# Node stage of a graph kernel: gates from tanh, inverse roots on GpSimd, and the feed-forward's two products interleaved

## What was changed

The sigmoid is replaced: ScalarE takes tanh of half the argument and VectorE multiplies by 0.5 and adds 0.5. Square root on ScalarE and reciprocal on VectorE are replaced by two instructions on GpSimd, an addition of 1e-5 and a power of -0.5, each on 128x5; the division by the width moves into the squares. One dummy activation at the start of each layer and one ahead of each node stage ask for the Exp and Gelu tables. TensorE alternates `expand` of group i with `contract` of group i-1 product by product, and turns the rows of group i+1 in the middle of the keys of group i-1. ScalarE takes the gate of group i+2 in the middle of group i's eight Gelus. VectorE does `attended` of group i+1 between the statistics of group i and its scaling, and the addition of the feed-forward after the scaling. The last store of each table is split in two.

```diff
 HALF = GW // 2
 BIG = 1.0e30
 ROUNDS = 4
+STORES = [(BW * i, BW * (i + 1)) for i in range(NI - 1)] + [(NB - BW, NB - 2), (NB - 2, NB)]
+NS = len(STORES)
 START = (RING - 1) * NG + 1
...
-                    sp.wait_ge(a_ev, START + NB * l + BW * (i + 1))
-                    sp.dma_start(kv_table[i * GW:(i + 1) * GW, :].rearrange("(b p) k -> p b k", p=P),
-                                 kvst[:, i * BW:(i + 1) * BW, :]).then_inc(tab_out, 16)
+                for first, end in STORES:
+                    sp.wait_ge(a_ev, START + NB * l + end)
+                    sp.dma_start(kv_table[first * P:end * P, :].rearrange("(b p) k -> p b k", p=P),
+                                 kvst[:, first:end, :]).then_inc(tab_out, 16)
...
+            for first, end in STORES[:NI - 1] + [(NB - BW, NB - 1), (NB - 1, NB)]:
+                sp.wait_ge(pair_s, START + 2 * (end // BW) + (end % BW > 0))
+                sp.wait_ge(dst_ps, START + -(-end // BW))
+                sp.dma_start(src_table[first * P:end * P, :].rearrange("(b p) k -> p b k", p=P),
+                             kvst[:, first:end, 0:HID]).then_inc(tab_out, 16)
...
+            def root(sums, out, nth):
+
+                pool.wait_ge(rooted, START + nth)
+                pool.tensor_tensor(guarded[:, :], sums, eps[:, :], ALU.add).then_inc(guard_set, 1)
+                pool.wait_ge(guard_set, START + nth + 1)
+                pool.tensor_tensor(out, guarded[:, :], half_power[:, :], ALU.pow).then_inc(rooted, 1)
+
+            def row_root(l, i, last):
+                pool.wait_ge(sums_ready, START + NI * l + i + 1)
+                root(st[5][:, :], st[6][:, :], nth_root(l, "row", i, last))
+
+            def x_root_of(i):
+                pool.wait_ge(x_sums, START + i + 1)
+                root(st[1][:, :], x_root[:, :], nth_root(L - 1, "x", i, True))
+
             def gather_rest(l, table, width):
                 for k in range(REM):
                     gather_chunk(k, turn_of(l, FULL, k), l, table, width, min(CH, PLACES - (RING * FULL + k) * CH))
 
-            with pool.Fori(0, L) as l:
+            def gather_layer(l):
                 with pool.Fori(0, FULL) as i:
                     for k in range(RING):
                         gather_chunk(k, turn_of(l, i, k), l, kv_table, KVW)
                 gather_rest(l, kv_table, KVW)
...
+            with pool.Fori(0, L - 1) as l:
+                gather_layer(l)
+                for i in range(NI):
+                    row_root(l, i, False)
+            gather_layer(L - 1)
+            for what, i in LAST_ROOTS:
+                if what == "row":
+                    row_root(L - 1, i, True)
+                else:
+                    x_root_of(i)
             with pool.Fori(0, FULL) as i:
                 for k in range(RING):
                     gather_chunk(k, turn_of(L, i, k), L, src_table, HID)
             gather_rest(L, src_table, HID)
+            for nth, (i, m) in enumerate(ASKED):
+                pool.wait_ge(var_ready, START + nth + 1)
+                root(var_of[2 * i + m], inv_of[2 * i + m], (L + 1) * NI + nth)
...
-            def deviation(out, width, sums=st[5]):
-
-                return act.activation(out[:, :], sums[:, :], ACT.Sqrt, bias=eps[:, 0:1], scale=1.0 / width)
+            def table_of(function, nth):
+
+                act.wait_ge(seeded, START + nth)
+                act.activation(table_seed[:, 1:2], table_seed[:, 0:1], function).then_inc(seeded, 1)
...
                 act.wait_ge(act_req, START + NI * l + i + 1)
-                act.activation(beta[:, i * BW:(i + 1) * BW], logit[:, 2, i * BW:(i + 1) * BW], ACT.Sigmoid).then_inc(act_ans, 1)
-
-            def deviations(l, i):
-                act.wait_ge(sums_ready, START + NI * l + i + 1)
-                deviation(st[3], HID).then_inc(deviations_ready, 1)
-
-            def x_deviations(i):
-                act.wait_ge(x_sums, START + i + 1)
-                deviation(x_dev, 64, st[1]).then_inc(x_devs, 1)
+                act.activation(beta[:, i * BW:(i + 1) * BW], logit[:, 2, i * BW:(i + 1) * BW], ACT.Tanh, scale=0.5).then_inc(act_ans, 1)
...
                 for k in range(8):
                     f, s = k // 2, k % 2
+                    if k == 4 and i + 2 < NI:
+                        gate(l, i + 2)
                     act.wait_ge(ffn_ps, START + 8 * (NI * l + i) + k + 1)
                     act.activation(g1[i % 2][:, f, s * HALF:(s + 1) * HALF], bank[2 + k % 2][:, 0:HALF], ACT.Gelu,
                                    bias=cols[:, f:f + 1]).then_inc(ffn_act, 1)
...
                 act.wait_ge(ld_layer, 64 * (l + 1))
+                table_of(ACT.Gelu, 2 * l + 1)
                 gate(l, 0)
-                deviations(l, 0)
                 gate(l, 1)
-                normed(l, 0)
-                feed(l, 0)
-                deviations(l, 1)
-                gate(l, 2)
-                gate(l, 3)
-                normed(l, 1)
-                feed(l, 1)
-                for i in range(2, NI):
-                    if last:
-                        x_deviations(i - 2)
-                    deviations(l, i)
-                    if i == NI - 2:
-                        gate(l, NI - 1)
+                for i in range(NI):
+                    if last and i > 2:
+                        turned_x(i - 3)
+                        sources(i - 3)
                     normed(l, i)
                     feed(l, i)
-                    if last:
-                        turned_x(i - 2)
-                        sources(i - 2)
                 if last:
-                    for i in (NI - 2, NI - 1):
-                        x_deviations(i)
+                    for i in range(NI - 3, NI):
                         turned_x(i)
                         sources(i)
...
-            def deviations_of(*asked):
-                for i, m in asked:
-                    act.wait_ge(var_ready, START + ASKED.index((i, m)) + 1)
-                    act.activation(dev_of[2 * i + m], var_of[2 * i + m], ACT.Sqrt, bias=eps[:, 0:1], scale=1.0 / 64)\
-                        .then_inc(var_ans, 1)
-
             act.wait_ge(flag_ps, START + 1)
             act.copy(flagT, bank[4][0:NB, 0:P]).then_inc(flag_out, 1)
-            means_turned(0)
-            activated(0)
-            means_turned(1)
-            activated(1)
-            means_turned(2)
-            deviations_of((0, 0))
-            activated(2)
-            means_turned(3)
-            deviations_of((1, 0), (0, 1))
-            activated(3)
-            means_turned(4)
-            deviations_of((2, 0), (1, 1))
-            activated(4)
-            deviations_of((3, 0), (2, 1), (3, 1), (4, 0), (4, 1))
+            for i in range(NI):
+                means_turned(i)
+                activated(i)
...
-            def expand(l, i):
+            def expand(l, i, k):
+                f, s = k // 2, k % 2
+                pe.wait_ge(t_out, START + 2 * (NI * l + i) + 2)
+                pe.wait_ge(ffn_act, START + 8 * NI * l + max(8 * i + k - 1, 0))
+                pe.matmul(bank[2 + k % 2][:, 0:HALF], w_1[:, f * HID:(f + 1) * HID],
+                          zT[i % 2][:, s * HALF:(s + 1) * HALF], start=True, stop=True).then_inc(ffn_ps, 1)
+
+            def contract(l, i, k):
+                s, f = k // 4, k % 4
                 r = NI * l + i
-                pe.wait_ge(t_out, START + 2 * r + 2)
-                for k in range(8):
-                    f, s = k // 2, k % 2
-                    pe.wait_ge(ffn_act, START + 8 * NI * l + max(8 * i + k - 1, 0))
-                    pe.matmul(bank[2 + k % 2][:, 0:HALF], w_1[:, f * HID:(f + 1) * HID],
-                              zT[i % 2][:, s * HALF:(s + 1) * HALF], start=True, stop=True).then_inc(ffn_ps, 1)
-
-            def contract(l, i, between=None):
-                r = NI * l + i
-                for s in range(2):
-                    pe.wait_ge(h_new, START + 2 * r)
-                    for f in range(4):
-                        pe.wait_ge(ffn_act, START + 8 * r + 2 * f + s + 1)
-                        mm = pe.matmul(bank[5 + s][:, 0:HALF], w_2[:, f, :], g1[i % 2][:, f, s * HALF:(s + 1) * HALF],
-                                       start=(f == 0), stop=(f == 3))
-                        if s == 1 and f == 1 and between is not None:
-                            between()
+                pe.wait_ge(h_new, START + 2 * r)
+                pe.wait_ge(ffn_act, START + 8 * r + 2 * f + s + 1)
+                mm = pe.matmul(bank[5 + s][:, 0:HALF], w_2[:, f, :], g1[i % 2][:, f, s * HALF:(s + 1) * HALF],
+                               start=(f == 0), stop=(f == 3))
+                if f == 3:
                     mm.then_inc(f2_ps, 1)
 
...
             def finish_group(l, i, last):
                 if not last:
+                    pe.wait_ge(h_new, START + 2 * NI * l + 2 * i + 1)
+                    keys(l + 1, i, range(2))
+                    if i + 2 < NI:
+                        turn_rows(l, i + 2, last)
```

(102 more changed lines are left out.)

## The computation

```python
def _transformer_conv(h, src, dst, ...):
    q = (h @ Wq.T + bq)[dst]; k = (h @ Wk.T + bk)[src]; v = (h @ Wv.T + bv)[src]
    ex = jnp.exp(alpha - amax[dst])            # alpha: q.k of every edge and head
    out = segment_sum(ex / denom[dst] * v)     # 8 heads of 16
    x_r = h @ Ws.T + bs
    beta = jax.nn.sigmoid(jnp.concatenate([out, x_r, out - x_r], axis=-1) @ Wbeta.T)
    return beta * x_r + (1.0 - beta) * out
for i in range(4):
    res = h
    h = _transformer_conv(h, ...)
    h = _layer_norm(h + res, ln_g[i], ln_b[i])              # rsqrt(v + 1e-5)
    h = gelu(h @ W1[i].T + b1[i]) @ W2[i].T + b2[i] + h     # 128 -> 512 -> 128
x = _layernorm(x + h @ Wo.T + bo)
msg = silu([x[src], x[dst], rbf] @ mw1 + mb1) @ mw2 + mb2
agg = segment_sum(msg, dst) / count
out = _layer_norm(silu([x, agg] @ uw1 + ub1) @ uw2 + ub2)
x = _layernorm(x + out)
```

## The kernel as it stood

| what | value |
|---|---|
| measured time, median of 3 runs | 5785.04 us (5784.23 to 5785.56) |
| the profiled execution | 5785.7 us, span 5783.9 us |
| busy in the span: PE, DVE, ACT, POOL | 76%, 71%, 48%, 66% |
| POOL waiting for the stores of the key and value table | 384.1 us in 3 waits |
| node stage between layers 0 and 1: first VectorE instruction to the last store's landing | 1152.98 to 1243.28 us |
| there, one `attended` on VectorE | 3.1 us (1162.54 to 1165.67) |
| there, `differences` and `mixed` on VectorE | 5.3 us (1155.91 to 1161.22) |
| there, the keys of one group | 3.2 us |
| the last layer's node stage, to the landing of the last store | 4563.49 to 4667.85 us |
| after the last product of the kernel | 5760.5 to the span's end, 5783.9 us |
| the last square root of the kernel: ScalarE, then VectorE's reciprocal | 0.30 and 0.19 us |

### One profiled run, no edit

The page is one execution under the profiler, slowest core; times in us unless marked ns, Lnnn a source line. Parts: engine busy times, 40 slices in busy tenths (PEclk is TensorE's granted clock), DMA queues, the critical chain, the costliest instruction groups (busy, mean ns, idle before and its releaser), DMA issues.

```text
span 5783.9 us, 106855 instructions
## 1 busy us (share of the span) xinstructions
PE 4382.3 (76%) x23108; PEld 3550.6 (61%) x23109; DVE 4118.7 (71%) x11259; ACT 2801.1 (48%) x6459; POOL 3830.0 (66%) x4041
## 2 busy tenths in 40 slices
PE   4677777777777777777777777877777777777777
PEld 2566666646666665566666655666666566666665
DVE  6787877768877777687777776777777744444444
ACT  0455555545555554455555554555555544444442
POOL 3677777537777774377777735777777257777771
PEclk7777777787777776877777778777777788888886
DMA  5344444324444442344444423444444122222220
GB/s 139 105 110 110 110 110 110 82 72 110 109 110 109 109 109 71 86 110 110 110 109 110 109 60 96 110 109 109 110 109 109 37 59 61 60 60 60 60 60 21
DMA packets 266929, 536.13 MB, mean 93 GB/s; under 512 B 116236, under 2 KB 148416, under 8 KB 266236
## 3 DMA queue, kind: packets, MB, share of 16 engines
q0 software_dynamic: 180992, 490.24, 32.1%
q1 hardware_dynamic: 78627, 35.76, 2.5%
q10 hardware_dynamic: 6936, 6.69, 0.3%
HBM read 512.29 MB, written 18.02 MB: 92 GB/s over the span
## 4 chain that ended last, share of the span: by engine, by line
POOL 49%; issue 23%; PE 11%; DVE 9%; ACT 3%; DVEq 2%; POOLq 1%; DMA 1%; SPq 0%; ACTq 0%
POOL slots L473 49%; PE bank L735 3%; DVE acc L1131 2%; PE bank L753 2%; PE bank L894 1%; DVEq L303 1%; PE bank L903 1%; ACT oh L506 1%; PE bank L862 1%; DMA slots<-flat_rst 1%; PE bank L774 1%; PE bank L801 0%; ACT slots L621 0%; DVE slots L1083 0%; POOLq L470 0%
## 5 line engine op out<-in xcount | busy, mean ns | idle before, releaser
L473 POOL DMA_INDIRECT slots<-kv_table,idx x3224 | 3060.8, 949 | 1419.9 <-issue 977.8
L753 PE MATMUL bank<-slots,oh 128*128 128x136 f32 (+1 forms) x8160 | 1529.2, 336 | 324.1 <-DVE acc L1131 319.0
L735 PE MATMUL bank<-qs,ohT 128*128 x8160 | 1655.4, 349 | 107.3 <-ACT ohT L498 38.7
L753 PEld LDWEIGHTS bank<-slots,oh 128*128 128x128 f32 x8160 | 1341.3, 237 | 450.2 <-DVE acc L1131 405.9
L735 PEld LDWEIGHTS bank<-qs,ohT 128*128 128x128 f32 x8160 | 1404.6, 250 | 308.5 <-issue 286.5
L1131 DVE TENSOR_TENSOR acc<-acc,bank 128x136 f32 (+1 forms) x4080 | 1188.3, 291 | 545.9 <-PE bank L753 192.8
L498 ACT ACTIVATE ohT<-bank,miss 128x512 f32<-128x512 f32 x1020 | 684.9, 683 | 1204.4 <-PE bank L727 1203.6
L473 POOL DMA_INDIRECT slots<-src_table,idx x806 | 762.3, 946 | 385.8 <-issue 245.3
L506 ACT ACTIVATE oh<-iota,rel_e 128x128 f32<-128x128 f32 x3200 | 972.9, 388 | 0.0
L1146 DVE TENSOR_TENSOR slots<-slots,bank 128x512 f32<-128x512 f32 x816 | 557.5, 683 | 72.3 <-DMA slots<-kv_table,idx 66.8
L1221 DVE TENSOR_TENSOR slots<-slots,bank 128x544 f32<-128x544 f32 x816 | 582.7, 715 | 13.0 <-PE bank L801 2.7
(11 more groups left out here) (237 smaller groups left out, 3897.8 us busy)
## 6 DMA issues: line engine op xcount, KB each, us to landing
slots<-kv_table,idx POOLq DMA_INDIRECT x3224
kv_table<-slots SPq DMA_DIRECT2D x20, 660.0 KB, 3.4
slots<-src_table,idx POOLq DMA_INDIRECT x806
resets<-flat_len ACTq DMA_DIRECT2D x51, 128.0 KB
idx<-src_e SPq DMA_DIRECT2D x255, 8.0 KB
terms<-flat_rel SPq DMA_DIRECT2D x255, 12.0 KB
w<-in_w SPq DMA_DIRECT2D x8, 256.0 KB, 5.2
resets<-flat_rst SPq DMA_DIRECT2D x1, 1632.0 KB
```

What stands on the lines that cost most here:

```text
L473: pool.indirect_dma_start(slots[:, k, t, 0:width], None, table, bass.IndirectOffsetOnAxis(ap=idx[:, k, t:t + 1], axis=0))\
L735: mm = pe.matmul(o, ohT[:, j % 2, t, :], qs[:, blocks[j * G + t], 0:HID], start=True, stop=basis is None)
L753: mm = pe.matmul(bank[6 + part % 2][:, o:o + width], oh[:, k % 2, t, :], slots[:, k, t, HID:HID + width], start=True, stop=True)
```

## Expected

Between layers, the chain of VectorE's work, gate and products was taken to set the group periods. Savings of 12 us there and about 3 in the last layer, less 1 to 2 in the tail, made -13, shaded to -11: 5774 us, range 5757 to 5791.

## On the chip

New time over old: 1.0014, so close to no change.

| | before | changed |
|---|---|---|
| median | 5786.8 us (37 runs, 5780.9 to 5790.4) | 5794.59 us (37 runs, 5792.1 to 5799.6) |
| ratio | | 1.0014, 95% interval 1.0009 to 1.0020 |
| the profiled execution | 5785.7 us, span 5783.9 us | 5797.05 us, span 5794.9 us |

The forecast was 5774 us with a range of 5757 to 5791 us. The profiled executions differ by 11 us, the medians by 7.8: the profiled one of the changed kernel is 2.5 us above its median.

What follows compares the result with a forecast made beforehand.

Steps and rivals of the forecast that it cites:

- 13 by its sum: Whole kernel: three stages save 12 us, last layer about 3, tail loses 1 to 2; shaded to -11 for uncounted hand-overs.
- the last layer gains about 3 us by the same account: Last layer's node stage: the chain reckoning used between layers, applied to its chain ending at 4665.1 us, saves about 3 us.
- the sixteen interleaved products 6.6 us: TensorE in the node stages: a group's sixteen interleaved products need some 6.6 us together.
- the eight second products of a group 3.2: TensorE in the node stages: eight second products, 16 passes, take 3.2 us.
- periods of 15.0 and 11.1 us: Stages between layers: 15.0 us for groups 2 and 3, 11.1 for group 4, which has no `attended`.
- 12 us in three stages: Stages between layers: 3.5 us saved a stage, plus half a microsecond from the shorter last store.
- The half microsecond for the shorter last store: End of each stage between layers: the shorter last store saves half a microsecond a stage.
- loses 1 to 2: Tail: three GpSimd roots stand in the open and cost 1 to 2 us.
- GpSimd's power takes several microseconds and stands in the open some 16 times: Four layers and tail: at 2 us more each, 5806 us; chance of slower by over 0.2% was 0.10.

## Looking back

### Why the prediction was wrong

The forecast was 5774 us, 11 us less than before (13 by its sum); the time was 7.8 us more than before.

**The main cause.** The new order in the last layer's node stage, and the inverse roots on GpSimd in the tail, cost more than the three stages between layers gained. Putting back the old order in the last layer's node stage alone brought 6.8 of the 7.8 us back (5787.8 us, ratio to before 1.0001); putting back only the tail's roots on ScalarE and VectorE brought 5.2 us back (5789.4 us), of which the trace places 3.9 in the tail. In the traces the last stage grew from 105.3 to 116.7 us and the stretch from the last gather to the end from 108.5 to 113.1, while the three stages between layers shrank by 6.6 us in sum.

**The step that failed: "the last layer gains about 3 us by the same account".** The sign was wrong: the stage lost 11.5 us in the trace, and 8.2 of them came back with the old order. The account that was carried over from the stages between layers failed there in three places.

- *The gate.* It stands in the middle of the Gelus. In the last layer it hangs the last products of group 2's series on VectorE's norm over 64 features, its statistics and `attended`: 21.2 us from group 0's output products to group 1's, against 15.8 with the old order. This interval has 5.3 of the 8.2 us, and 2.2 were lost ahead of it.
- *The products.* The forecast gave the sixteen interleaved products 6.6 us, 0.41 each, and the eight second products of a group 3.2. A product of two passes takes 0.54 us at full clock, so they take 8.6 to 8.9 and 4.3; the 3.2 us stand in the chain of the kernel before for twelve passes of sixteen. In the last layer they come in series with output products, those of the message tables, the turn and the scaling on ScalarE. Such an interval took 15.3 us where the clock was full throughout, against 16.1 before, where twelve of the sixteen passes of the second products ran while VectorE was at the norm over 64 features. So the series itself gains 0.8 us a group; with 6.6 us for the products it would be about 13 us, a gain of 3 (an estimate: 15.3 less 2.3).
- *The clock* was not in the sum. After the waits of the new order the granted clock was at 0.50, 0.61 and 0.74 in stretches of 4 us, and the same product took 1.07 us: the sixteen took 10.6 us, the interval 17.0, and on the chain of the last stage that is 5.6 us in three groups.

Two attempts to get the clock or the gate's wait out by other means brought nothing: spare products in the gaps held the clock at 1.00 for 52 us and then it fell all the same (5794.2 us), and gates moved out of the Gelus shortened one interval from 21.2 to 15.7 us and lengthened the next from 17.0 to 21.1 (5796.5 us). What is shown is the cost of the order as a whole, 6.8 us. How it divides between the gate's wait and the clock is read from the intervals of single traces and not parted by a run, since both move together; why the clock fell in the run with spare products stays open.

**The stages between layers: the mechanism was right, the size was not.** The forecast had periods of 15.0 and 11.1 us and counted 12 us in three stages; the turns stand 15.0 and 12.3 us apart, and 6.6 us were gained. The keys were done 1.9 us sooner instead of 3.5. Up to the last sixteen products the forecast had 65.6 us from the stage's start, and the trace has 65.4; from there to the last keys it had 17.4 us and the trace has 19.3. There the products were mis-sized: 8.6 us instead of 6.6, and 4.3 instead of 3.2. That the first 65 us agree is in part luck: VectorE started group 2 at 22.8 us instead of 24.5, and the periods were longer than forecast by about as much, with the inverse root of group 4 in the open. The half microsecond for the shorter last store came to 1.0 us in three stages, of 1.5 forecast: from the last keys to the first gather 0.7 us more in the first, 0.4 less in the second and 1.3 less in the third. In the last layer the split brought nothing: the landing was 0.7 us shorter, and 0.8 us more passed ahead of it. With the old order put back in all stages, those three took 272.4 us against 267.7: the interleaving is worth 4.7 of the 6.6 us.

**The tail: "loses 1 to 2".** It lost 4.6 us. Two roots stood in the open there at 1 us more each, where the forecast had three. The other 2.8 us are at the very end: the program ended 5.4 us after the issue of its last store in every trace with GpSimd's roots in the tail, and 2.6 or 2.8 us after it without them. That was not in the sum.

**The rival: GpSimd's power takes several microseconds and stands in the open some 16 times.** It takes 1.17 us, and with a multiplication of 0.2 us in its place 4.8 us came off the whole kernel by the medians (3.2 by the means): three to five exposures' worth. In the one trace of that kernel nothing came off between layers.

**The tables.** The forecast gave their loads no term of their own, and they mattered little. ScalarE's loads fell from 179 to 111, at 1.283 us each, but with the new arithmetic in the old order a group's period between layers went only from 14.0 to 13.7 us, and the three stages gained 1.9 us. In "ScalarE: Activation LUTs", "What ACT_TABLE_LOAD costs", the Trainium skill gives about 1.28 us for a load, and about 2.66 us for a switch with the drain that it adds. The load agrees; the drain doesn't show here: in the kernel before, 1.3 us pass from the end of the scaling to the first Gelu, with the load between them, and that measurement decides.

### What to carry to other kernels

A reordering that fills an engine's gaps pays where that engine is not itself the chain. Price it stage by stage: here it gave 1.6 us to each of three stages and took 6.8 us in the one where VectorE had a second norm to do ahead of the same gate. When products move onto the chain, count the passes in the row that their price is read from (3.2 us were twelve, not sixteen), and price them at the clock that is granted after the waits in front of them, too. And before work moves to an engine that had long finished, look at the end of the program and not only at its instructions.

### What the runs showed of the hardware

- A GpSimd power over 128x5 float32 took 1.17 us, addition or multiplication of the same size 0.195 us. In the tail, with VectorE working beside it, the addition took 0.37 us and the power up to 1.42 us.
- With GpSimd's last arithmetic near the end, the span ended 5.4 us after the issue of the last output store (six traces), against 2.6 and 2.8 us without it (two traces).
- The granted clock fell to 0.63 and 0.52 in a stretch in which TensorE was busy 4.00 of 4 us, right after one with 3.20 of 4 busy, while the kernel before held 1.00 with 3.3 to 4.0 us busy of every 4 in most of the same stage.
- The same program text of the last stage, run in the kernel whose tail was changed, had intervals of 21.2, 16.5 and 15.2 us between outputs where the changed kernel had 21.2, 17.0 and 16.9: 2.2 us in the stage, with the same instructions in it; the clock differed.
